# Redoing every other w_x product inside the scan, and new ends of the per-tile stage

**Profile.** How to read it: one execution, slowest core, us unless ns; L and a number is a source line. 1 busy time by engine, 2 the same in 40 slices (tenths; PEclk the granted TensorE clock), 3 DMA queues, 4 the chain that set the end, 5 groups by cost and what they waited for, 6 DMA issues and landing times.

```text
span 1588.7 us, 33677 instructions
## 1 busy us (share of the span) xinstructions
PE 1443.8 (91%) x6381; PEld 989.1 (62%) x6381; DVE 1353.0 (85%) x5707; ACT 1334.1 (84%) x2740; POOL 1131.4 (71%) x1052
## 2 busy tenths in 40 slices
PE   2899999999999999999999999999799998697561
PEld 1566666666666666666666666666466665475341
DVE  3799999999999999999999999999599985695464
ACT  2799999999999999999999999999699985595461
POOL 3777777777777777777777777777477763099676
PEclk9999999999999999999999999999899999799996
DMA  2345555555554445544555444554745555889999
GB/s 72 110 154 160 159 159 159 159 159 159 159 159 159 159 159 159 159 159 158 159 157 159 159 157 158 156 160 158 279 159 186 185 160 159 332 342 417 419 399 381
DMA packets 129740, 306.54 MB, mean 193 GB/s; under 512 B 22048, under 2 KB 22176, under 8 KB 129696
## 3 DMA queue, kind: packets, MB, share of 16 engines
q1 hardware_dynamic: 128976, 305.22, 57.2%
q10 hardware_dynamic: 720, 0.86, 0.2%
HBM read 204.80 MB, written 101.20 MB: 193 GB/s over the span
## 4 chain that ended last, share of the span: by engine, by line
PE 82%; DMA 7%; POOL 2%; issue 2%; ACT 1%; SPq 1%; DVE 1%; POOLq 0%; DVEq 0%; ACTq 0%
PE bank L367 27%; PE bank L346 10%; PE bank L351 9%; PE bank L353 9%; PE bank L352 9%; PE bank L358 7%; PE bank L413 7%; PE bank L437 4%; DMA out<-arena 3%; DMA out<-ahead 2%; POOL arena L814 1%; DMA rs_rows<-rs_turn 1%; ACT tail L731 1%; DMA ahead<-w_x 1%; DMA arena<-rs_rows 1%
## 5 line engine op out<-in xcount | busy, mean ns | idle before, releaser
L367 PE MATMUL bank<-arena,value_T 128*128 128x512 f32 x1024 | 483.0, 594 | 0.0
L788 POOL TENSOR_TENSOR arena<-arena,ln_rows 128x512 f32<-128x512 f32 x128 | 164.4, 1285 | 250.7 <-ACT arena L687 250.7
L469 DVE BATCH_NORM_STATS2 st<-arena 128x6 f32<-128x128 f32 x1536 | 317.3, 273 | 24.9 <-DMA arena<-in_x_t 12.8
L351 PE MATMUL bank<-y_hi,key_lo 128*128 128x512 f32 x512 | 323.4, 632 | 0.0
L367 PEld LDWEIGHTS bank<-arena,value_T 128*128 128x128 f32 x1024 | 184.5, 190 | 133.7 <-issue 123.2
L346 PE MATMUL bank<-ident,arena 128*128 128x128 f32 x1536 | 233.8, 275 | 36.6 <-ACT arena L694 22.6
L687 ACT ACTIVATE arena<-arena,shift,rs_a 128x128 f32<-128x128 f32 x512 | 209.8, 482 | 30.8 <-DVE shift L502 28.7
L346 PEld LDWEIGHTS bank<-ident,arena 128*128 128x128 f32 x1536 | 188.0, 143 | 75.1 <-ACT arena L694 17.2
L799 POOL TENSOR_TENSOR rs_b<-veps_b,neg_half 128x8 f32<-128x8 f32 x132 | 217.4, 1647 | 10.5 <-POOL veps_b L796 0.2
L777 POOL TENSOR_TENSOR rs_a<-veps_a,neg_half 128x8 f32<-128x8 f32 x129 | 211.0, 1636 | 14.5 <-POOL veps_a L773 6.6
L694 ACT ACTIVATE arena<-arena,shift,rs_a 128x128 f32<-128x128 f32 x512 | 210.0, 482 | 4.1 <-DVE shift L516 4.1
(11 more groups left out here) (112 smaller groups left out, 2937.2 us busy)
## 6 DMA issues: line engine op xcount, KB each, us to landing
arena<-rs_rows SPq DMA_DIRECT2D x132, 512.0 KB, 4.8
arena<-in_x_t SPq DMA_DIRECT2D x128, 256.0 KB, 4.6
arena<-in_x_c SPq DMA_DIRECT2D x128, 256.0 KB, 5.0
x_prime<-arena SPq DMA_DIRECT2D x128, 256.0 KB, 2.0
w_x<-arena SPq DMA_DIRECT2D x128, 256.0 KB, 4.7
arena<-x_prime SPq DMA_DIRECT2D x36, 512.0 KB, 10.1
out<-arena SPq DMA_DIRECT2D x36, 512.0 KB, 11.1
ahead<-x_prime SPq DMA_DIRECT2D x28, 512.0 KB, 10.1
```

Of the source, the lines that this page charges most:

```text
L351: pe.matmul(bank, lo, m_hi, start=True, stop=False)
L367: return pe.matmul(p_kv[:, :], value_T[:, j * C:(j + 1) * C], hid[j], start=(j == 0), stop=(j == HB - 1))
L469: s_ = dve.bn_stats(st[k][:, 6 * j:6 * j + 6], tile[:, j * C:(j + 1) * C])
```

**Starting point.**

| | before |
|---|---|
| median of 3 runs | 1587.82 us (1587.35 to 1587.83) |
| profiled execution, its own time | 1590.49 us |
| profiled execution, span | 1588.7 us |
| PE busy | 1443.8 us (91%) |
| DVE busy | 1353.0 us (85%) |
| ACT busy | 1334.1 us (84%) |
| POOL busy | 1131.4 us (71%) |
| granted TensorE clock, mean | 0.978 |

**Task.**

```
x = x + metaformer(layernorm_c(x))            # x', 4 x 128 channels x 16384 tokens
W_x = layernorm_t(x') @ W.T                   # per token
W_x = (W_x - mean) * rsqrt(var + eps) * gamma + beta     # moments over all columns
y_s = sigmoid(W_x[s] + y_(s-1) @ V.T)         # 64 steps in the kernel's order
out = x' + y
```

**Patch.** In the scan, steps 17, 19, ..., 51 (18 steps) no longer load w_x. Their row factors are split into two fp32r halves by GpSimd, stored to HBM, and loaded for two of these steps at a time as two partitions of 1024 columns. TensorE spreads them over 128 partitions by a product with ones (spread), VectorE multiplies x' of the step by them into the slot's w_x half (scaled), and TensorE accumulates wfs_T (the w_x weights with the batch normalisation's scale in them) times this and V times the state in one bank. VectorE's own step (argument) falls away there. The buffer of a step's factors is loaded anew only when its last spread is through (the wait on redo_mm). All stores of out are waited for on four semaphores in place of sixteen.

In the per-tile stage the loads of the first seven slots are issued one with each of 14 tiles instead of together behind tile step 111; the moments of the first 120 tiles are aggregated within the stage; VectorE's preparation of the weights stands in the midst of the first steps; ScalarE runs one Silu ahead of the stage. The core of the diff:

```diff
+    REDO = list(range(SLOTS + 1, L - WARM, 2))
...
+    BN_EARLY, BN_LAG = 120, 11
...
+        rse_halves = nc.dram_tensor("rse_halves", (len(REDO), 2, NC), f32, kind="Internal").ap()
...
-        wx_in, xp_in, out_done = sems("wx_in", SLOTS), sems("xp_in", SLOTS), sems("out_done", SLOTS)
+        wx_in, xp_in, out_done = sems("wx_in", SLOTS), sems("xp_in", SLOTS), sems("out_done", 4)
...
+        def rse_spread(i, g):
+            bank = banks[4 + 2 * (i % 2) + g * CH // N]
+            return bank[:, g * CH % N:g * CH % N + CH]
+
+        def row_part(i, g):
+            at = g * CH % N
+            return redo_rows[i % 2][g * CH // N][0:2, at:at + CH]
...
-            with nc.Fori(16, NT - 16 - UNROLL + 1, UNROLL, engines=[sp.engine], hint_back_edge=True) as base:
+            with nc.Fori(16, NT - 32 - UNROLL + 1, UNROLL, engines=[sp.engine], hint_back_edge=True) as base:
                 for m in range(UNROLL):
                     load_and_store(base, m)
 
-            for s in range(AHEAD):
-                for k in range(TPS):
-                    sp.wait_ge(wx_stored[k], 16 * (s + 1))
-                    sp.wait_ge(xp_stored[k], 16 * (s + 1))
-                load_wx(s)
-                load_xp(s)
-            tails = iter(range(L - WARM, L))
-            for m in range(NT - 16, NT + 11):
+            for k in range(TPS):
+                sp.wait_ge(wx_stored[k], 16 * AHEAD)
+                sp.wait_ge(xp_stored[k], 16 * AHEAD)
+            for m in range(NT - 32, NT + 11):
                 load_and_store(0, m)
+                if m < NT - 32 + 2 * AHEAD:
+                    s = (m - NT + 32) // 2
+                    load_xp(s) if m % 2 else load_wx(s)
...
+            raw = rs_rows.rearrange("(n k c) -> n k c", k=2, c=N)[2 * REDO[0] + PAIR_B:2 * (REDO[-1] + 1) + PAIR_B, 1, :]
+            for t in range(TPS):
+                sp.dma_start(rse_rows[:, t * N:(t + 1) * N],
+                             raw.rearrange("(i t) c -> t i c", t=TPS)[t, 0:2 * len(REDO) - 1:2, :]).then_inc(rse_raw, 16)
             for s in range(AHEAD, SLOTS):
                 load_wx(s)
                 load_xp(s)
+            sp.wait_ge(rse_split, 2 * TPS)
+            for k in range(2):
+                for t in range(TPS):
+                    sp.dma_start(rse_halves[:, k, t * N:(t + 1) * N], halves[k][t][0:len(REDO), :].bitcast(f32)).then_inc(rse_kept, 16)
+            sp.wait_ge(rse_kept, 16 * 2 * TPS)
+
+            def load_rse(i):
+                for t in range(TPS):
+                    sp.dma_start(redo_rows[i % 2][t][0:2, :].bitcast(f32), rse_halves[i, :, t * N:(t + 1) * N]).then_inc(rse_in[i % 2], 16)
+
+            load_rse(0)
+            load_rse(1)
             for s in range(L):
                 sp.wait_ge(added, TPS * (s + 1))
-                sp.dma_start(columns(out, s), xp_step(s)).then_inc(out_done[s % SLOTS], 16)
-                if s + SLOTS < L - WARM:
+                sp.dma_start(columns(out, s), xp_step(s)).then_inc(out_done[s % 4], 16)
+                if s + SLOTS in REDO:
+                    i = REDO.index(s + SLOTS) + 2
+                    if i < len(REDO):
+                        sp.wait_ge(redo_mm, i - 1)
+                        load_rse(i)
+                elif s + SLOTS < L - WARM:
                     for g in range(G):
                         sp.wait_ge(z_mm[g], WARM + s + 1)
                     load_wx(s + SLOTS)
                 e = s - 2
+                if e >= 0:
+                    sp.wait_ge(out_done[e % 4], 16 * (e // 4 + 1))
                 if e >= 0 and e + SLOTS < L:
-                    sp.wait_ge(out_done[e % SLOTS], 16 * (e // SLOTS + 1))
                     load_xp(e + SLOTS)
-            for s in range(SLOTS):
-                sp.wait_ge(out_done[s], 16 * (L // SLOTS))
+            for s in out_done:
...
+            def spread(i):
+
+                pe.wait_ge(rse_in[i % 2], 16 * TPS * (i // 2 + 1))
+                if i > 1:
+                    pe.wait_ge(redo_ok, G * (i - 1))
+                for g in range(G):
+                    mm = pe.matmul(rse_spread(i, g), both_ones[:, :], row_part(i, g), start=True, stop=True)
+                mm.then_inc(redo_mm, 1)
+
             for s in range(L):
+                if s == 2:
+                    pe.transpose(banks[6][:, 0:C], wf_T[:, :], ident[:, :]).then_inc(wf_turned, 1)
+                if s == 6:
+                    pe.wait_ge(diag_ok, 2)
+                    pe.matmul(banks[7][:, 0:C], wf[:, :], diag[:, :], start=True, stop=True).then_inc(wfs_mm, 1)
+                if s == REDO[0]:
+                    pe.wait_ge(wfs_ok, 1)
                 for g in range(G):
                     pe.wait_ge(y_ok[g], WARM + s)
-                    v_y(g, group(wx_step(s - 1), g) if s else first_y[g])
+                    y = group(wx_step(s - 1), g) if s else first_y[g]
+                    if s in REDO:
+                        pe.wait_ge(redo_ok, G * REDO.index(s) + g + 1)
+                        pe.matmul(banks[g][:, 0:CH], wfs_T[:, :], group(wx_step(s), g), start=True, stop=False)
+                        pe.matmul(banks[g][:, 0:CH], V_T, y, start=False, stop=True).then_inc(z_mm[g], 1)
+                    else:
+                        v_y(g, y)
+                if s + 4 in REDO:
+                    spread(REDO.index(s + 4))
...
+            def early_moments():
+
+                dve.wait_ge(bn_ok, BN_EARLY)
+                dve.bn_aggr(bn_mv[:, :], bn_parts[:, 0:6 * BN_EARLY]).then_inc(bn_dve, 1)
+                dve.wait_ge(bn_dve, 1)
+                triple = bn_parts[:, 6 * BN_EARLY - 3:6 * BN_EARLY]
+                dve.memset(triple[:, 0:1], float(BN_EARLY * N)).then_inc(bn_dve, 1)
+                dve.tensor_copy(triple[:, 1:2], bn_mv[:, 0:1]).then_inc(bn_dve, 1)
+                dve.tensor_scalar(triple[:, 2:3], bn_mv[:, 1:2], float(BN_EARLY * N), None, ALU.mult).then_inc(bn_dve, 1)
...
+                if first(base, n2):
+                    prepare_halves()
...
+                if first(base, n1):
+                    prepare_products()
...
-            step(0, 0)
...
-            phase1(dve, step, 1)
+            phase1(dve, step, (BN_EARLY + BN_LAG, early_moments))
 
 
             dve.wait_ge(bn_ok, NT)
-            dve.bn_aggr(bn_mv[:, :], bn_parts[:, :]).then_inc(bn_dve, 1)
-            dve.wait_ge(bn_dve, 1)
+            dve.wait_ge(bn_dve, 4)
+            dve.bn_aggr(bn_mv[:, :], bn_parts[:, 6 * BN_EARLY - 3:]).then_inc(bn_dve, 1)
+            dve.wait_ge(bn_dve, 5)
...
+            def scaled(i):
+
+                s = REDO[i]
+                dve.wait_ge(xp_in[s % SLOTS], 16 * (s // SLOTS + 1))
+                dve.wait_ge(added, TPS * (s - SLOTS + 1))
+                dve.wait_ge(redo_mm, i + 1)
+                for g in range(G):
+                    dve.tensor_tensor(group(wx_step(s), g), group(xp_step(s), g), rse_spread(i, g), ALU.mult).then_inc(redo_ok, 1)
+
+            loads = [0] * SLOTS
             for s in range(L):
-                if s < L - WARM:
-                    dve.wait_ge(wx_in[s % SLOTS], 16 * (s // SLOTS + 1))
-                for g in range(G):
-                    argument(g, wx_step(s), WARM + s)
+                if s not in REDO:
+                    if s < L - WARM:
+                        loads[s % SLOTS] += 16
+                        dve.wait_ge(wx_in[s % SLOTS], loads[s % SLOTS])
+                    for g in range(G):
+                        argument(g, wx_step(s), WARM + s)
+                if s == 3:
+                    dve.wait_ge(wf_turned, 1)
+                    dve.tensor_copy(wf[:, :], banks[6][:, 0:C]).then_inc(diag_ok, 1)
+                    dve.tensor_scalar(diag[:, :], ident[:, :], bn_scale[:, 0:1], None, ALU.mult).then_inc(diag_ok, 1)
+                if s == 8:
+                    dve.wait_ge(wfs_mm, 1)
+                    dve.tensor_copy(wfs_T[:, :], banks[7][:, 0:C]).then_inc(wfs_ok, 1)
+                if s + 2 in REDO:
+                    scaled(REDO.index(s + 2))
...
+            act.wait_ge(pool_prep, 3)
+            act.activation(table_first[:, :], neg_half[:, 0:1], ACT.Silu)
             phase1(act, step)
-            act.activation(sigmoid_first[:, :], neg_half[:, 0:1], ACT.Sigmoid)
+            act.activation(table_first[:, :], neg_half[:, 0:1], ACT.Sigmoid)
...
+            kept = 0
             for s in range(L):
+                kept += s not in REDO
                 for g in range(G):
-                    state(g, group(wx_step(s), g), WARM + s)
+                    if s in REDO:
+                        act.wait_ge(z_mm[g], WARM + s)
+                        act.activation(group(wx_step(s), g), banks[g][:, 0:CH], ACT.Sigmoid, bias=bn_bias[:, 0:1]).then_inc(y_ok[g], 1)
+                    else:
+                        state(g, group(wx_step(s), g), WARM - 1 + kept)
...
-            pool.wait_ge(bn_dve, 2)
+            pool.wait_ge(bn_dve, 6)
```

(71 more changed lines are left out.)

**Outcome.** New time over old: 1.0477, so slower.

The changed kernel takes 1664.11 us (median of 4 runs, 1663.12 to 1664.47) against 1587.82 us before (4 runs, 1587.35 to 1589.93): 1.0477 times as long, 95% interval 1.0459 to 1.0495. The profiled execution has a span of 1662.6 us, where 1588.7 us stood before. The forecast was 1636 us, 1603 to 1662: the right side, the size too small.

What follows compares the result with a forecast made beforehand. TensorE was taken to bound the per-tile stage, transfers the scan. A serial ring from 1417 to 1590 us plus 67 us of transfers gave 1657, less 16 1641, lowered to 1636 us; 8 in 10 between 1603 and 1662.

Steps and rivals of the forecast that it cites:

- serial ring: Scan: each pair of steps waits in turn on issue, landing, multiplies and matmuls; starts near 1417 us, 14 turns end at 1590.
- forecast turn: Scan, one pair of steps: issues, landing, multiplies, argument and sigmoid, matmuls, spread and semaphores, 12.4 us in all.
- the eight matmuls: Scan, TensorE's products in each pair of steps: eight of 0.45 us, 3.6 us together.
- the time behind the ring: End of the scan: some 53 transfers left after 1590 us, 67 us at full rate.
- the 5 us taken off for overlap: Whole kernel: 1641 us lowered to 1636, since landing and multiplies in the scan may overlap a little.
- its 23 us from 18 loads fewer: Scan: 18 of 166 transfers go, about 23 us if nothing else binds.
- The per-tile stage gives back 16 us: Per-tile stage: spread-out loads, early moments and an earlier start together save 16 us.
- The start: Start of the kernel: the earlier first table and reordered start save a few us.
- the spread-out loads: Per-tile stage: loads of seven slots, formerly issued at once, give back about 10 us when spread out.
- The early moments: Per-tile stage: they take 2 of the 3.63 us aggregation off the path.

**Why the prediction was wrong in size and right in direction.**

The main cause of the slowdown is a serial ring through the sync engine. In the changed kernel it waits, before it may issue the load of x'(s+14), until TensorE has spread factors behind redone step s+12; step s+12 itself needs its own x', which was issued right behind the release before (the release is the end of that wait). Loads, multiplication and products of a pair of steps then run one after the other, 13.65 us a pair over 14 turns, with the DMA share at about 0.6. The number that shows it: with the same work and bytes, but the wait placed behind the load and four steps later, the kernel took 1551.0 us in place of 1664.1, and the DMA share was 1.02. The redone steps by themselves are a gain of 16.6 us: without them, with the new ends of the per-tile stage kept, it took 1567.6 us.

The step that failed is one term of the forecast turn: the eight matmuls, put at 3.6 us, took 5.9, as TensorE's granted clock fell to half in the wait ahead of them. Two smaller terms failed with it, the time behind the ring and the 5 us taken off for overlap.

Point by point:

- *The scan would not get its 23 us from 18 loads fewer, but run in a serial ring.* Right. The sync engine waited 136 us for the spread between 1400 and 1600 us. The ring began at 1399.6 us, where 1417 less 16, 1401 us, had been forecast.
- *A turn takes 12.4 us.* This term was mis-sized, at the eight matmuls. They were put at 3.6 us, 0.45 us each. The row that this was read from gives a little more, 66.42 us over 137 matmuls or 0.485 each, 3.9 us for eight, and it stands where TensorE was busy throughout at a granted clock of 0.96. In the ring they took 5.9 us (1474.22 to 1480.14 in one turn), the first 1.22 us and the next four 0.85 each: TensorE had stood idle for 5 us while x' landed and was multiplied, and the granted clock of the 2 us ahead of them was 0.50, 1.2 of 2.4 GHz. The other terms came to 7.7 us against 8.8 forecast: issues of the factors 0.6 us (forecast 1.2, with that of x'), issue and landing of x' 4.0 (4), multiply, argument and sigmoid up to the first product 2.4 (2.8, as the four groups overlap), spread and semaphore 0.8 (0.8). Together 13.6 us. So the matmuls cost 2.3 us more and the rest 1.1 us less, which cancels in part, by luck. The last wait of the ring ended at 1590.1 us, 16 us later than the 1574 forecast (1590 less 16). With nine useless matmuls in each of TensorE's waits, 135 in all, the products took 0.43 us, most turns 11.4 us, and the kernel 1635.4 us: the clock was worth 29 us.
- *Fifty-three transfers remain then, 67 us.* From the last wait of the ring at 1590.1 us to the end of the span at 1662.6 it was 72.5 us. The transfers ran at 419 GB/s from 1600 to 1643 us as forecast, but 285 GB/s in the ten microseconds ahead of it and 350 in the last twenty. This was 5 us too few.
- *The sum of 1641 us was brought down to 1636 since landing and multiplication might overlap.* They did not: each multiply waited for the whole x' of its step. These 5 us had no row behind them. Of the miss of 28 us the ring's 16, the 5.5 behind it and these 5 are 26.5; the remaining 1.5 lie between the span of 1662.6 us and the median time.
- *The per-tile stage gives back 16 us.* It gave 21: the warm-up's first matmul moved from 1366.3 to 1345.0 us. Pairs of the same instruction in the two traces show where. The start gave 9.1 us (the same GpSimd multiply of the first tiles at 28.99 us in place of 38.07), more than the "few" forecast, and 8.8 of them were left at the product that stands at 1074.15 us before and at 1065.38 after. Behind the spread-out loads the lead was 23.2 us (1287.68 against 1264.48), so they gave 14.4 us where 10 had been forecast: TensorE was busy 60.00 of 60 us in place of 48.28, and at a granted clock of 1.00 in place of 0.89. The early moments, forecast at 2 us, did not pay in this trace: the last aggregation fell from 3.63 to 0.40 us, but the early one, 3.32 us, stands in the chain of waits itself at 1305.55 us. TensorE stood idle for 3.0 us until 1311.77, its next products took 0.43 us in place of 0.23, and the lead fell from 23.2 (1322.08 against 1298.87) to 18.5 us (1334.59 against 1316.04). That is 4.7 us lost for 3.2 gained. No run has the early moments alone taken out.

The Trainium skill, "TensorE: Matmul & The Clock Gate", What's actually happening, says that the throttled state is the default and that activity releases it. By that rule an idle wait ahead of a block of matmuls costs twice, once as the wait and once as slower matmuls behind it, and the trace agrees: 0.85 us a product behind the idle wait, 0.43 with the wait filled. The Trainium skill, "DMA: Bandwidth & Descriptors", Queues, rings and completion order, says that each DMA engine consumes the descriptors of a ring in order. This case agrees: x' landed after about 4 us when it was issued first behind a release, and after 7.0 to 8.5 us when, with the wait placed behind the load, it was issued as the last of five.

**What to carry to other kernels.**

When one in-order queue serves several purposes, a wait placed in it for one purpose (here for a buffer of a few KB) delays all transfers behind it: follow each wait back to the load that it depends on, and count how many iterations lie between that load's issue and the wait. The number of pairs of steps that the ring spans divides its length, so moving the wait by two steps, with nothing else changed, took the kernel from 1664.1 to 1561.8 us, 102 us less. The order behind the wait counts as well: with the ring spanning two pairs in both, the kernel took 1561.8 us where x' was issued first behind the wait, and 1609.2 where it was issued last of five (its granted clock fell as well, to 0.85 on average from 1395 to 1500 us against 1.00). And price the operations of such a ring at the clock that they will find, not at the one of the busy stretch where you read them.

**What the runs showed of the hardware.**

- In the changed kernel the granted clock was down to 0.50 at the end of the about 5 us in which TensorE waited in each turn, and came back during the products: 0.85 us each, then 0.43. From 1400 to 1575 us it averaged 0.75. With nine useless matmuls in each wait it averaged 0.98 over the same stretch, and yet fell again in single turns.
- A load's landing went with its place in the queue: 512 KB of x' landed after 4.0 us when first into an empty queue, after 7.0 to 8.5 us behind four other transfers, and after 6.1 to 6.6 us when first behind the wait in a queue that never emptied (the wait ahead of the load, two steps later). A store of out took 11.1 us in the saturated scan of before.
- With the wait behind the load and four steps later TensorE's busy time was 104.74 of 105 us beside a DMA share of 1.02. The redone steps gave 16.6 us there, less than the 23 us of their transfers. From 1395 to 1509 us that run's chain of waits is TensorE alone, 6.17 us a pair of steps, so its products are the likely limit of the rest; no run with fewer products tested that.
